# GpSimd rests five clearings behind each four indirect transfers, in place of four, in both spreads and the first sum

## The edit

PAUSES, the default number of memsets of a rest, goes from 4 to 5. The gathers of the second sum ask for 4 as before. The rests that clear the accumulator take five strips of 96 columns each time in place of four; the accumulator is covered sooner, and the memsets behind that go to the idle tile.

```diff
-PAUSES, IDLE = 4, 96
+PAUSES, FEWER, IDLE = 5, 4, 96
...
-    def pool_pause(self, pool, row=None):
+    def pool_pause(self, pool, row=None, clearings=PAUSES):
         sums, width = self.acc[:, :, :].rearrange("p h d -> p (h d)"), HB * (D + 1)
-        for k in range(PAUSES):
+        for k in range(clearings):
             if self.pauses:
                 pool.wait_ge(self.idled, self.pauses)
             at = width if row is None else (row * PAUSES + k) * IDLE
...
             if j % FOUR == FOUR - 1:
-                self.edges.pool_pause(pool)
+                self.edges.pool_pause(pool, clearings=FEWER)
```

## The computation

```python
xn = _layernorm(x)
msgs = edge_weight[:, None] * xn[src]                       # layer 0
agg = segment_sum(msgs, dst, num_segments=6250)             # the first sum
x = x + gnn0(agg) + linear_attention_mixer(xn)              # 4 blocks deep
x = x + moe(_layernorm(x))                                  # 8 experts
xn = _layernorm(x)
h = xn @ W_layer.T + b_layer                                # layer 1
v = leaky_relu(a1[src] + a2[dst])                           # row = src, col = dst
att = softmax of v over the edges of each src
out = segment_sum(att[:, None] * h[dst], src, 6250)         # the second sum
x = x + out + mixer1(xn)
x = x + ffn1(_layernorm(x))
```

## Baseline

| | us |
|---|---|
| median of three | 5813.76 |
| lowest, highest | 5810.78, 5817.93 |
| profiled execution | 5810.67 |
| its span | 5808.9 |
| TensorE busy | 5203.9 (90%) |
| GpSimd (POOL) busy | 3894.4 (67%) |

### Its profile

The page is one execution under the profiler, slowest core; times in us unless marked ns, Lnnn a source line. Parts: engine busy times, 40 slices in busy tenths (PEclk is TensorE's granted clock), DMA queues, the critical chain, the costliest instruction groups (busy, mean ns, idle before and its releaser), DMA issues. The chain is left out here.

```text
span 5808.9 us, 89997 instructions
## 1 busy us (share of the span) xinstructions
PE 5203.9 (90%) x25856; PEld 4417.8 (76%) x25856; DVE 3328.1 (57%) x8790; ACT 2912.1 (50%) x7114; POOL 3894.4 (67%) x6672
## 2 busy tenths in 40 slices
PE   5679999999989999899887999996777888888899
PEld 2568887888878888788776888885555666666788
DVE  8667776444545555433335555554776777777631
ACT  6345554455555556555544333333445555555444
POOL 1677787777676767777767777776665777777000
PEclk8799999999999999999998999997988999999999
DMA  2322112113343333343334222213333333333300
GB/s 79 89 74 53 49 46 64 45 45 104 102 120 104 102 102 106 111 115 107 107 119 126 58 53 61 53 49 98 96 90 84 103 107 108 103 107 102 99 20 34
DMA packets 378641, 493.47 MB, mean 85 GB/s; under 512 B 97840, under 2 KB 316072, under 8 KB 375720
## 3 DMA queue, kind: packets, MB, share of 16 engines
q0 software_dynamic: 135008, 236.92, 15.5%
q1 hardware_dynamic: 243144, 250.81, 14.7%
HBM read 385.16 MB, written 102.30 MB: 84 GB/s over the span
## 5 line engine op out<-in xcount | busy, mean ns | idle before, releaser
L308 POOL DMA_INDIRECT edges_g<-xn_rows,edges_idx x880 | 859.0, 976 | 363.3 <-issue 232.3
L2079 POOL DMA_INDIRECT messages_g<-h_rows,edges_record x880 | 841.3, 956 | 334.6 <-issue 229.8
L248 POOL DMA_INDIRECT sorted_dst<-edges_record,edges_place x784 | 802.7, 1024 | 363.1 <-issue 221.0
L248 POOL DMA_INDIRECT sorted_src<-edges_record,edges_place x784 | 769.4, 981 | 253.2 <-issue 213.7
L1231 PE MATMUL mixer_f_ps<-mixer_f_out,mixer_w 128*128 128x250 f32 x3200 | 750.0, 378 | 12.3 <-issue 11.1
L1242 PE MATMUL mixer_y_ps<-mixer_w,mixer_g 128*125 128x256 f32 x3200 | 724.5, 380 | 0.0
L1231 PEld LDWEIGHTS mixer_f_ps<-mixer_f_out,mixer_w 128*128 128x128 f32 x3200 | 608.2, 192 | 82.9 <-issue 13.6
L1242 PEld LDWEIGHTS mixer_y_ps<-mixer_w,mixer_g 128*125 128x125 f32 x3200 | 594.2, 188 | 84.8
L280 POOL MEMSET edges_idle<- 128x96 f32 x3064 | 569.3, 186 | 132.1
L2251 PE MATMUL messages_s_ps<-messages_g,messages_one 128*128 128x257 f32 x1760 | 476.6, 417 | 124.9 <-DVE messages_one L2162 116.6
L1388 ACT ACTIVATE mixer_g<-mixer_f_ps,mixer_b 128x250 f32<-128x250 f32 x800 | 326.8, 465 | 358.2 <-PE mixer_f_ps L1231 356.9
(11 more groups left out here) (545 smaller groups left out, 10393.6 us busy)
## 6 DMA issues: line engine op xcount, KB each, us to landing
mixer_q<-qT SPq DMA_DIRECT2D x100, 250.0 KB
mix_rows<-mixer_rows SPq DMA_DIRECT2D x100, 250.0 KB
qT<-mixer_qT SPq DMA_DIRECT2D x75, 250.0 KB, 3.0
mixer_rows<-mix_rows SPq DMA_DIRECT2D x75, 250.0 KB
edges_g<-xn_rows,edges_idx POOLq DMA_INDIRECT x880, 2.8
messages_g<-h_rows,edges_record POOLq DMA_INDIRECT x880
sorted_dst<-edges_record,edges_place POOLq DMA_INDIRECT x784
sorted_src<-edges_record,edges_place POOLq DMA_INDIRECT x784
```

Source lines behind the costliest of these rows:

```text
L248: self.nc.gpsimd.indirect_dma_start(self.orders[s][0], bass.IndirectOffsetOnAxis(self.place[s][:, j:j + 1], 0), self.record[s][:, j, :], N ...
L308: self.nc.gpsimd.indirect_dma_start(self.g[n % GR][:, j, 0:D], None, self.table_d, bass.IndirectOffsetOnAxis(self.idx[:, t:t + 1], 0)).the ...
L2079: self.nc.gpsimd.indirect_dma_start(self.g[n % GR][:, j, :], None, self.table_d, bass.IndirectOffsetOnAxis(self.idx[:, t:t + 1], 0)).then_inc(
```

## Measured

Run time went up by 1.5%.

The changed kernel takes 5899.33 us (median of 8 executions, 5888.36 to 5905.32); the kernel before takes 5811.8 us (8 executions, 5805.39 to 5817.93). The ratio is 1.0150, with a 95% interval of 1.0139 to 1.0161: 87.5 us slower. The profiled execution took 5889.64 us, so the trace after shows 5887.8 - 5808.9 = 78.9 us of it; it lies at the low end of its own kernel's times.

A forecast was written before the change was run, and what follows sets the result against it. The prediction took GpSimd, where it ends last, to bound the kernel: 5814 + 32 (beside the experts) + 23 (end of the first sum) + 1 (its start) = 5870 us, range 5844 to 5892.

The forecast's parts named there:

- the start of the first sum: First gathers of the first sum: they come some 43 us later, which may cost a few us; 1 us added.
- the message layer: Second spread beside the message layer: its 20 rests add 4.6 us, expected to be covered by other work.
- beside the experts: Experts' block: GpSimd sets its end, so 142 rests x 0.229 = 32.5 us lie nearly all on the path; 32 taken.
- the end of the first sum: Last some 600 us of the first sum: 100 rests run without slack and cost 23 us.
- The rival, that longer rests let transfers run faster: In all three places: transfers drain, the 976 ns mean falls, loads land sooner; about 5795 us, chance of faster 0.07.

## Afterwards

### Why the time went the way forecast, but by more

The direction and the main mechanism were right: a rest of five clearings is 0.23 us longer than one of four, and where GpSimd ends last that is paid. The forecast was 5870 us, from 5844 to 5892; 5899.33 was measured. The terms of two places were too small: 1 us for the start of the first sum, where the traces show some 16, and nothing for the message layer, where they show 4.5. The forecast's 56 us more than before were 32 beside the experts, 23 at the end of the first sum, 1 at its start and nothing in the message layer.

**The main cause.** GpSimd's instruction stream is the path at four places, and the longer rest is paid at each. (The first spread is its scattering of the edge records before the first sum over edges; the second spread is the one for the second sum, beside the mixer, the message layer and the experts.) Put in alone beside the experts, it made the kernel 0.51% slower (5840.12 us); in the first spread alone 0.39% (5832.52 us); in the first sum alone 0.29% (5826.86 us). The first spread and the first sum together gave 0.68%, their sum, and the whole second spread gave 0.65%. Those two halves make 1.33%, where the change has 1.50%. With intervals of 0.11 to 0.14 points on each side the difference, some 10 us, is not clear of the noise. In the traces, the two halves lengthen the span by 41.1 and 36.3 us, together 77.4, and the change by 78.9.

**Beside the experts: right.** The forecast read that TensorE was through at 3987.2 us while GpSimd was busy until 3993.4, and took 142 x 0.229 = 32 us. With only these rests longer, TensorE's last matmul came 1.0 us later and the next block began 29.2 us later; in the change itself this stretch grew by 32.5 us. That it met the forecast to the microsecond is partly luck. In the change, the way from GpSimd's first scatter there to its last grew by 36.7 us (837.0 to 873.7), more than 142 x 0.229, and some 5 us of it came back behind the last scatter, where the sorted list was read in sooner.

**The end of the first sum: right.** GpSimd had no real wait for room behind 2439 us. 23 us were forecast, for 100 rests; 92 lie there, 80 of the sum and 12 of the second spread, which makes 21. The change stretches GpSimd's way from its last such wait to its last gather from 542.0 to 564.3 us, 22.3 more; the sum's own rests alone make 18.5 of it.

**The start of the first sum: the step that failed.** The forecast said that the first gathers come some 43 us later, "which may cost a few us; I add 1". They came 40.5 us later (1353.7 to 1394.2), and TensorE stood for 16.9 us. The slack was there to be read. Timeline of GpSimd in the kernel before, first and last of the first batch's eight gathers, and from its page the median time from a gather's issue to its landing, 2.8 us:

```profile
1353.67 1.04 POOL L308 DMA_INDIRECT edges_g<-xn_rows,edges_idx  x1 [0.28 <-POOL edges_idx L300]
...
1363.41 0.95 POOL L308 DMA_INDIRECT edges_g<-xn_rows,edges_idx  x1 [0.30 <-issue]
```

```profile
edges_g<-xn_rows,edges_idx POOLq DMA_INDIRECT x880, 2.8
```

So the batch had landed by about 1363.4 + 2.8 = 1366.2, and ScalarE, which scales it for TensorE, came to it at 1391.87: 25.7 us of slack. In the change the eighth gather was issued at 1404.90, 41.5 us later, and 41.5 less 25.7 is 15.8; ScalarE scaled the batch 15.9 us later. With the forecast's own 43 us of delay it would have been 17. GpSimd's 130.6 us of waits for room in the ring were taken as cover for all that comes earlier. They are room behind the start: they let GpSimd catch up with TensorE, but they don't give TensorE the first batch. With the rests of the first spread alone longer, the stall is 16.69 us and the kernel 20.6 us slower, 17.7 us in its trace.

**The message layer: a smaller miss.** Its 20 rests were expected to be covered. The stretch from the last matmul of the first sum to the first of the experts grew by 4.5 us (144.0 to 148.5), and by 4.9 with only the second spread's rests longer; in the four other kernels that leave this layer's rests as they were it is 143.7 to 145.6 us. GpSimd ends that block, too: at the boundary behind it GpSimd waits the same 8.92 us before and after, as the one that comes last, while ScalarE's wait grew from 6.22 to 8.84 us.

These two terms, 15 and 4.5 us, bring the forecast's 56 to some 76, against 78.9 in the trace. The first is uncertain by several us: the traces of three kernels with the first spread untouched reach the first sum 5 to 8 us earlier than the trace before. The profiled execution took 5889.64 us, 10 us under its kernel's median; where an ordinary execution spends those is open.

**The rival, that longer rests let transfers run faster: out.** The mean indirect transfer of the first sum went from 976 to 974 ns, that of the first spread from 1024 to 1018 (4.7 us in all over 784), but it is 1016 ns in the kernel with narrow clearings (told next), whose rests are shorter. The forecast gave it 0.07. With five clearings of 8 columns, a rest shorter than four wide ones, the same number of instructions and waits as in the change took 5796.10 us, 16 us less than the kernel before. So it is the length of the rest that costs, not its instruction count, and no benefit of resting longer shows. In its trace the first sum ends 17.4 us earlier than before and the whole program 17.1; at the end of the experts' block GpSimd waits 15.04 us for the others, so nothing was gained there.

The Trainium skill, "GPSIMD Engine Reference", section 2.1 on instruction dispatch, says that every instruction of this engine goes through a software dispatcher before any element is touched. The clearings agree with a fixed part of some size: at a twelfth of the width one still takes 113 ns where it took 185. That the dispatcher is what fills it is not shown.

The Trainium skill, "DMA: Bandwidth & Descriptors", section on the anatomy of one DMA on the SWDGE path, gives about 2.0 us fixed and bytes / 436e3 us on top; for 128 rows of 1 KB an estimate by it is 2.3 us. The trace has 2.8 us from issue to landing for a gather, somewhat more. By either figure the landing is short beside the 40.5 us of delay, which is GpSimd's own.

### What to carry to other kernels

Waits of a producer count as slack only for what comes behind them. For work that must be there once, at a start, take the time at which it landed and the time at which its consumer came to it; the difference is the slack, and a delay beyond it is paid in full. Where blocks end together, look at each of them for who arrives last: 20 rests beside a short layer were paid as surely as 142 beside a long one.

### What the runs showed of the hardware

A GpSimd clearing behind another takes 185 ns at 128x96 and 113 ns at 128x8, where single short ones (128x8 of another tile) showed 139 ns before; with its gap of 43 to 46 ns a narrow one costs 0.16 us. By that estimate a fifth clearing costs 0.16 us even when it is narrow, but five narrow ones are shorter than four wide ones (0.78 us against 0.90).

The first gather came 40.5 us later, not 196 x 0.229 = 44.9. Eight of the 196 rests lie in an early part of the spread, and the 33rd transfer behind them starts at 187.2 us before and 186.9 us after; the other 188 make 43.1. The mean transfer of the spread fell from 1024 to 1018 ns, but to 1016 with rests shorter than before, so that the longer rest sped up the transfers is not shown.

Most of GpSimd's time goes to issuing the indirect transfers: within a four, one starts some 1.25 us after the last (0.95 us or a little more for one and 0.30 us between two), for gathers of 1 KB rows and for scatters of edge records alike, with rests of 0.78, 0.90 and 1.13 us.
